# One Mamba block with a mixture of experts on eight cores: the early time steps' dt finished from PSUM, and the routing's small arithmetic moved between engines

## The chip, the cores and the metric

The kernel runs on the 8 NeuronCores of one Trainium2 chip, one launch, no exchange between cores. Each core computes one quarter of the positions of one of the two sequences. The metric is device microseconds of the slowest core; lower is better. Within a core five engines run from their own instruction lists and meet at semaphores: PE (TensorE, matrix products into PSUM), DVE (VectorE), ACT (ScalarE), POOL (GpSimd) and SP (which issues most DMAs).

## The reference, cut to what matters

The input x is 2 x 2048 x 128. It is layer-normed to xn, and two things are added to x: a Mamba block of xn and a mixture of experts of xn.

```
xz = xn @ W_in.T;  u, z = split(xz)                       # 256 channels each
u  = silu(causal_conv4(u) + conv_b)
dt_r, B, C = split(u @ W_x.T)                             # 8, 16, 16 columns
dt = softplus(dt_r @ W_dt.T + b_dt)
h[t] = exp(dt[t] * A) * h[t-1] + dt[t] * u[t] * B[t]      # 256 channels x 16 states
y[t] = sum over states of h[t] * C[t];  y = (y + u * D) * silu(z);  out = y @ W_out.T

scores = sigmoid(xn @ gate_W) * route_scale               # 8 experts
the two largest scores of a token, divided by their sum, weigh two experts
expert e: gelu(xn @ W1[e] + b1[e]) @ W2[e] + b2[e];  a shared expert is always added
```

Softplus is computed as max(v, 0) + ln(1 + exp(-|v|)), with v the product with W_dt. Sigmoid is computed as 1 / (1 + exp(-v)).

## The kernel before, in words

A core owns 512 positions (the "own" columns). The state that enters them is approximated from a window of columns just before, as long as the state's decay needs: 600 columns for the slowest of the 16 states, 56 for the fastest. The last 112 columns ahead of the own ones are the "near" columns; the 488 before these are the "early" columns (`DEEPER`, width `DW`), which only the five slowest states need. An 8-column halo and spare rows aside, every wide instruction works on 128 partitions: channels, in two halves h = 0 and 1.

**The main loop** has 32 steps, `k = 0 .. 31`, one for each pair of state and half. For each step ACT writes the decay `exp(dt * A)` of 512 columns into a ring (line 764); DVE multiplies dt*u by B, which PE has spread over the partitions into PSUM (line 994), and runs the recurrence with a scan instruction (line 1019); POOL multiplies the result by C (line 687, tile `hc`); PE adds it to y in PSUM with an identity matrix (line 1204, `state_sum`). DVE's input terms are done in pairs ahead of even steps. Before steps 0, 8, 16 and 22 DVE also scans the windows of one group of states (lines 1004 and 1009), which gives the entering state.

**Everything else is placed into these steps by tables**: `PE_AT`, `ACT_AT`, `DVE_AT` and `POOL_AT` (lines 109 to 113) name the step at which an engine issues a piece of side work. Each engine issues strictly in the order written, so a wait holds back everything behind it on that engine. The side work that matters here:

- *dt of the early columns.* PE projects x_dbl at step 2 (`x_dbl`), ACT copies it out at its step 10 (line 769), PE projects dt of both halves at step 4 (line 1104, into the banks `pre_bank` and `post_bank`). At its step 13 ACT takes, for each half, |v| into `soft` (line 780) and max(v, 0) into `relu` (line 781, which also frees the bank), then exp and ln over both halves (lines 783 and 785). At step 9 DVE adds `relu` and `soft` over 976 columns into dt (line 1051). POOL waits for that at step 10 for dt*u (line 586), ACT at step 17 for the decays of the last window group (line 748).
- *The routing.* PE computes the logits; ACT takes exp(-v) at step 4 (line 837). DVE then runs seven parts after the scans of steps 5 to 11: add 1 (880), reciprocal (884), times the scale (886), the largest scores (889), their places (892), three comparisons and sums (894 to 896), a reciprocal of the sum (898). POOL finishes the gates in seven parts from step 12 on (lines 619 to 632), ACT copies them at step 18 (846), PE transposes them at step 14 (1239), ACT drains that at step 19 (807, 808), and PE spreads gates over the hidden units (1250), which DVE applies to the experts at steps 18, 18, 20 and 21 (line 1025).
- *The experts' first layer.* Four products and the shared one (lines 1234 and 1243), which share the two banks `pre_bank` and `post_bank` with the dt projection and with each other, in a fixed order: `ffn0` and `ffn1` are issued at PE's step 7, `ffn2`, `ffn3` and `shared` at its step 10. ACT drains them with gelu in its step 17 between two loads of its function table (lines 797 to 812). `ffn2` waits for the gelu of `ffn0`, and so on.

Of the kernel before, what the change touches and what calls it, by code (L numbers as in the profile page):

```python
# [12 lines left out]
ALU = mybir.AluOpType  # L13
# [18 lines left out]
DC = DI // P  # L32
# [67 lines left out]
def pre(item):  # L100
    return PRE_ITEMS.index(item) + 1
# [4 lines left out]

PE_AT = {'x_dbl': 2, 'dt0': 4, 'dt1': 4, 'ffn0': 7, 'ffn1': 7, 'ffn2': 10, 'ffn3': 10, 'shared': 10, 'gatesT': 14, 'experts': (21, 21, 21, 21)}
ACT_AT = {'window1': 5, 'logits': 4, 'silu': 5, 'x_dbl': 10, 'dt': 13, 'window2': 15, 'gelu': 17, 'gates': 18, 'gatesT': 19, 'window3': 17}  # L110
PE_FIRST = {'gate0': 16, 'gate1': 16, 'gate2': 17, 'gate3': 17}
DVE_AT = {'route': 5, 'dt': 9, 'asked': 30, 'gate': (18, 18, 20, 21)}
POOL_AT = {'window1': 2, 'window2': 5, 'gating': 12, 'dt': 10, 'window3': (11, 13, 14, 16, 17), 'last_c': (22, 24)}
DEEP_ROWS_AT = 4


AGAIN_PRODUCTS = ["xT", "conv0", "conv1", "x_dbl", "dt0", "dt1"]
ROUTE_PARTS, POOL_PARTS = 7, 7


def state_of(k):
# [3 lines left out]
def mamba_moe_kernel(nc, x, early, conv_w, w_dt, late, w_sh, bs1, route_scale, expert_rows_h, out):  # L125
    ctx = ExitStack()
    with ctx:
# [99 lines left out]
        def slots(t, first, n=4):  # L227
# [22 lines left out]
        names = ("zeroed x_near_in0 x_near_in1 x_deep_in weights_in chan_in conv_w_in conv_w_spread conv_w_copied w_dt_in z_in late_in near_rows_out rows_out stored B_deep_in B_near_in0 B_near_in1 "  # L250
                 "consts bn_done mv_done eps_added rstd_done normed xT_done xnT_done xnT_done_dve deep_xnT_done conv_w_done upper_conv_w_done raw_copied tapped pool_tapped zs_done logits_filled logits_drained A_done "
                 "near_filled u_done u_near_done x_dbl_done abs_done exp_done soft_done dt_done dtu_done w_dtu_done "
                 "deep_abs deep_exp deep_soft deep_dt "
                 "exponent_done asked_done flag_counted flag_set w_decay_done w_input_done w_scanned "
                 "BC_high BC_rest BC_mid BC_split split_zeroed pick_cast spread_done dA_done bu_done h_done hc_done hc_used pre_filled pre_drained post_filled post_drained "
                 "diag_done route routed expert_done gates_copied gates_moved "
                 "last_c_gate last_pool_hc last_hc gated last_filled last_done").split()
        S = {name: sem(name) for name in names}
        C_in = [sem("C_in%d" % n) for n in range(C_SLOTS // PAIR)]
# [279 lines left out]
        def _(pool):  # L539
# [114 lines left out]
            window_inputs(0)  # L654
            for k in range(STEPS):
                if k == POOL_AT["dt"]:
                    pool.wait_ge(S["deep_dt"], 1)
                    pool.wait_ge(S["pre_drained"], pre("conv1"))
                    pool.wait_ge(S["post_drained"], post("conv0"))
                    window_dtu(DEEPER, 1)  # L660
                for g in range(1, NEAR_GROUPS):
                    if k == POOL_AT["window%d" % g]:
                        pool.wait_ge(S["B_near_in1"], 16)
                        window_inputs(g)
                deep = [s for s, at in zip(GROUPS[DEEP], POOL_AT["window3"]) if at == k]
                if deep:
                    pool.wait_ge(S["w_dtu_done"], 2)
                    pool.wait_ge(S["B_deep_in"], 16 * DEEP_STATES)
                    window_inputs(DEEP, deep)
                n = k // DC  # L670
                if k == POOL_AT["last_c"][0]:
                    pool.wait_ge(S["w_scanned"], DC + len(GROUPS) - 1)
                    gate_last_c(0)

                pool.wait_ge(S["h_done"], k + 1)
                if k % (DC * PAIR) == 0:
                    pool.wait_ge(C_in[n % C_SLOTS // PAIR], 16 * (n // C_SLOTS + 1))
                if k >= HC_SLOTS:
                    pool.wait_ge(S["hc_used"], k + 1 - HC_SLOTS)
                if k == STEPS - DC:  # L680
                    pool.wait_ge(S["last_c_gate"], DC)
                    for half in range(HALVES):
                        cols = slice(half * T // HALVES, (half + 1) * T // HALVES)
                        pool.tensor_tensor(hc[:, k % HC_SLOTS, cols], ring[:, k % RING, cols], soft[:, 0, cols],
                                           ALU.mult).then_inc(S["last_pool_hc"], 1)
                    break
                pool.tensor_tensor(hc[:, k % HC_SLOTS, :], ring[:, k % RING, :], C_all[:, n % C_SLOTS, :], ALU.mult).then_inc(S["hc_done"], 1)  # L687
                gating_parts(k)
                if k == POOL_AT["last_c"][1]:
                    gate_last_c(1)  # L690
# [3 lines left out]
        def _(act):  # L694
# [79 lines left out]
            def deep_softplus():  # L774

                act.wait_ge(S["dt_done"], 1 + DC)
                for h in range(DC):
                    bank, filled, drained, n = place("dt%d" % h)
                    act.wait_ge(filled, n)
                    act.activation(soft[:, h, 0:DW], bank[:, 0:DW], ACT.Abs).then_inc(S["deep_abs"], 1)  # L780
                    act.activation(relu[:, h, 0:DW], bank[:, 0:DW], ACT.Relu).then_inc(drained, 1)
                act.wait_ge(S["deep_abs"], DC)
                act.activation(soft[:, :, 0:DW], soft[:, :, 0:DW], ACT.Exp, scale=-1.0).then_inc(S["deep_exp"], 1)
                act.wait_ge(S["deep_exp"], 1)
                act.activation(soft[:, :, 0:DW], soft[:, :, 0:DW], ACT.Ln, bias=1.0).then_inc(S["deep_soft"], 1)
# [42 lines left out]
            for k in range(2, STEPS):  # L828
                for g in range(1, len(GROUPS)):
                    if k == ACT_AT["window%d" % g]:  # L830
                        if g == DEEP:
                            act.wait_ge(S["deep_dt"], 1)
                        for h in range(DC):
                            window_decays(g, h)
                if k == ACT_AT["logits"]:
                    act.wait_ge(S["logits_filled"], 1)
                    act.activation(score.rearrange("p n e -> p (n e)"), y[1][:, 0:TT * NE], ACT.Exp, scale=-1.0).then_inc(S["logits_drained"], 1)
                if k == ACT_AT["silu"]:
                    silus()
                if k == ACT_AT["x_dbl"]:  # L840
                    deep_x_dbl()
                if k == ACT_AT["dt"]:
                    deep_softplus()
                if k == ACT_AT["gates"]:
                    act.wait_ge(S["routed"], POOL_PARTS)
                    act.activation(gates_c[:, :, 0:NE + 1], gates[:, :, :], ACT.Copy)
                    act.activation(gates_c[:, :, GP:GK], split[:, :, :, :].rearrange("p n s e -> p n (s e)"),
                                   ACT.Copy).then_inc(S["gates_copied"], 1)
                if k == ACT_AT["gelu"]:
                    gelus()  # L850
                if k == ACT_AT["gatesT"]:
                    drain(("gatesT",))
                decay(k)
# [4 lines left out]
        def _(dve):  # L858
# [13 lines left out]
            def routing(part):  # L872
# [2 lines left out]
                    return t[:, :, n:n + 1].broadcast_to([P, TT, NE])  # L875

                if part == 0:
                    dve.wait_ge(S["logits_drained"], 1)
                    dve.wait_ge(S["late_in"], 16 * N_LATE)
                    last = dve.tensor_scalar(score, score, 1.0, None, ALU.add)  # L880
                else:
                    dve.wait_ge(S["route"], part)
                if part == 1:
                    last = dve.reciprocal(score, score)
                elif part == 2:
                    last = dve.tensor_scalar(score, score, scale_s[:, 0:1], None, ALU.mult)
                elif part == 3:
                    for n in range(TT):
                        last = dve.max(top[:, n, :], score[:, n, :])
                elif part == 4:  # L890
                    for n in range(TT):
                        last = dve.max_index(top_at[:, n, :], top[:, n, :], score[:, n, :])
                elif part == 5:
                    dve.tensor_tensor(picked, number[:, :, :], of(top_at, 0), ALU.is_equal)
                    dve.tensor_tensor(wsum[:, :], top[:, :, 0], top[:, :, 1], ALU.add)
                    last = dve.tensor_tensor(picked2, number[:, :, :], of(top_at, 1), ALU.is_equal)
                elif part == 6:
                    last = dve.reciprocal(wsum[:, :], wsum[:, :])
                last.then_inc(S["route"], 1)

# [132 lines left out]
            for k in range(STEPS):  # L1033
# [9 lines left out]
                if k == DVE_AT["asked"]:  # L1043
                    compare_exponents()
                scan(k)
                part = k - DVE_AT["route"]
                if 0 <= part < ROUTE_PARTS:
                    routing(part)
                if k == DVE_AT["dt"]:
                    dve.wait_ge(S["deep_soft"], 1)  # L1050
                    dve.tensor_tensor(dt[:, :, DEEPER], relu[:, :, 0:DW], soft[:, :, 0:DW], ALU.add).then_inc(S["deep_dt"], 1)  # L1051
                for e, at in enumerate(DVE_AT["gate"]):
                    if at == k:
                        apply_gate(e)
# [301 lines left out]
```

## Time and profile before

| | us |
|---|---|
| time, median of three runs | 114.9 (113.91 to 115.59) |
| the profiled execution's own time | 114.18 |
| its span on the slowest core (core 1) | 112.4 |
| span of the fastest core | 109.6 |
| DVE busy on core 1 | 95.5 (85%) |
| PE busy on core 1 | 89.6 (80%) |
| POOL busy on core 1 | 72.5 (65%) |
| ACT busy on core 1 | 72.4 (64%) |

The profile is one execution; its time stands 0.7 us below the median of the runs. The span is measured on the core from its first to its last instruction, and the 1.8 us between it and the time lie around the kernel's instructions. Busy time counts an instruction from its start to its end, and consecutive instructions of one engine overlap a little, so that what an instruction costs its engine is read from its start to the start of the next one. All rows below are of core 1, the slowest, where no other core is named; time zero is the start of the core's span.

### The profile page before, as it was taken

How to read it: one execution, taken by the hardware profiler on the slowest of the kernel's cores; microseconds unless marked ns; L12 is line 12 of the kernel's file. 1: busy time of each engine (PE TensorE's matmuls, PEld its weight loads, DVE VectorE, ACT ScalarE, POOL GpSimd, SP SyncE). 2: the span in 40 equal slices, each digit the busy share in tenths (PEclk: the TensorE clock that was granted, in tenths of full speed). 3: DMA queues.
4: the chain of work that ended last, by engine and by line, in shares of the span. 5: the costliest groups of instructions: out<-in, count | busy, mean ns of one | idle time of the engine just before them, and what ended most of it. 6: DMA issues, size and time to landing. Idle time of an engine off the chain costs nothing.

```text
span 112.4 us, 1151 instructions; the slowest of 8 cores (109.6 to 112.4 us)
## 1 busy us (share of the span) xinstructions
PE 89.6 (80%) x261; PEld 40.0 (36%) x261; DVE 95.5 (85%) x151; ACT 72.4 (64%) x177; POOL 72.5 (65%) x102
## 2 busy tenths in 40 slices
PE   3999999988799869995098992963999819987870
PEld 2434444533353223341042431311448812322750
DVE  0364594885999999999999999999999999999950
ACT  0403318799999995899999681899700599990000
POOL 4070696727606989917697999999930487966500
PEclk9999599999999999999859999995589995899999
DMA  1778000005699000179991500320000000000012
GB/s 28 228 133 277 19 0 0 3 16 107 176 183 325 4 0 0 10 96 122 195 377 32 176 0 0 106 81 0 0 0 0 6 0 0 6 0 0 0 38 70
DMA packets 6071, 7.90 MB, mean 70 GB/s; under 512 B 2092, under 2 KB 3587, under 8 KB 6060
## 3 DMA queue, kind: packets, MB, share of 16 engines
q1 hardware_dynamic: 5752, 7.39, 26.9%
q10 hardware_dynamic: 308, 0.39, 1.1%
q14 instruction: 8, 0.07, 0.2%
q8 instruction: 3, 0.05, 0.2%
HBM read 7.47 MB, written 0.31 MB: 69 GB/s over the span
## 4 chain that ended last, share of the span: by engine, by line
DVE 34%; issue 29%; PE 21%; ACT 9%; POOL 3%; DVEq 0%; POOLq 0%
DVE w_decay L1009 9%; DVE bu L994 9%; DVE ring L1019 7%; PE bu L1123 5%; PE bu L1081 4%; PE y L1204 3%; ACT ring L764 3%; POOL hc L687 2%; ACT w_decay L748 2%; DVE dt L1051 2%; PE bu L1140 2%; DVE x_tok L869 1%; PE pre_bank L1285 1%; PE bu L1126 1%; DVE hid L1025 1%
## 5 line engine op out<-in xcount | busy, mean ns | idle before, releaser
L687 POOL TENSOR_TENSOR hc<-ring,C_all 128x512 f32<-128x512 f32 x30 | 38.8, 1309 | 10.5 <-DVE ring L1019 10.4
L1204 PE MATMUL y<-hc,early_s 128*128 128x512 f32 x60 | 35.4, 697 | 6.4 <-POOL hc L687 6.1
L1019 DVE TENSOR_TENSOR_SCAN ring<-ring,w_decay,bu 128x512 f32<-128x512 f32 x32 | 39.6, 1262 | 0.1
L764 ACT ACTIVATE ring<-dt,early_s 128x512 f32<-128x512 f32 x32 | 20.7, 709 | 0.2 <-POOL hc L687 0.2
L994 DVE TENSOR_TENSOR bu<-dtu,spread 128x512 f32<-128x512 f32 x32 | 20.3, 679 | 0.0
L1204 PEld LDWEIGHTS y<-hc,early_s 128*128 128x128 f32 x60 | 12.4, 221 | 20.5 <-POOL hc L687 14.2
L757 ACT ACTIVATE w_input<-dt,early_s 128x76 f32<-128x76 f32 (+7 forms) x32 | 12.7, 403 | 7.6 <-DVE w_decay L1009 7.6
L1096 PE MATMUL spread<-split_BC,pick 128*128 128x512 bf16 x16 | 6.7, 428 | 9.1 <-DVE bu L994 8.4
L748 ACT ACTIVATE w_decay<-dt,early_s 128x56 f32<-128x56 f32 (+7 forms) x32 | 10.2, 399 | 0.1
L1009 DVE TENSOR_TENSOR_SCAN w_decay<-w_decay,w_input 128x616 f32<-128x616 f32 (+2 forms) x3 | 9.9, 3315 | 0.0
L1096 PEld LDWEIGHTS spread<-split_BC,pick 128*128 128x128 bf16 x16 | 1.6, 103 | 19.4 <-DVE bu L994 16.7
L1123 PE MATMUL bu<-gates_c 128*88 128x352 f32 x10 | 6.0, 782 | 1.8 <-POOL one_col L544 1.8
L595 POOL TENSOR_TENSOR w_input<-w_dtu,B_deep 128x264 f32<-128x264 f32 (+4 forms) x5 | 6.9, 1378 | 0.0
L610 POOL TENSOR_TENSOR soft<-zs,C_all 128x512 f32<-128x512 f32 x2 | 2.6, 1294 | 6.0 <-DVE w_decay L1009 6.0
L757 ACT ACTIVATION_READ_ACCUMULATOR w_input<-dt,early_s 128x1 f32 x32 | 6.1, 191 | 0.0
L861 DVE BATCH_NORM_STATS2 bn<-x_tok 128x6 f32<-128x128 f32 x9 | 2.0, 279 | 4.7 <-DMA x_tok<-x 4.7
L602 POOL TENSOR_TENSOR w_input<-w_dtu,B_near 128x224 f32<-128x224 f32 (+2 forms) x6 | 5.1, 868 | 1.1 <-DMA B_near<-BC_rows 1.1
L586 POOL TENSOR_TENSOR w_dtu<-dt,u 128x224 f32<-128x224 f32 (+1 forms) x2 | 2.9, 1456 | 3.8 <-DVE dt L961 2.7
L562 POOL TENSOR_SCALAR e_rows_sb<-soft,early_s 128x112 f32<-128x112 f32 x4 | 2.6, 656 | 4.2 <-ACT soft L708 4.2
L702 ACT ACTIVATE conv_w_all<-pre_bank 128x512 f32<-128x512 f32 x1 | 0.6, 598 | 5.8 <-PE pre_bank L1126 5.8
L1081 PE MATMUL bu<-xnT,w_conv 128*128 128x512 f32 x8 | 4.2, 666 | 0.0
L1123 PEld LDWEIGHTS bu<-gates_c 128*88 128x88 f32 x10 | 2.5, 262 | 4.4 <-issue 2.6
(185 smaller groups left out, 148.2 us busy)
## 6 DMA issues: line engine op xcount, KB each, us to landing
C_all<-BC_rows SPq DMA_DIRECT2D x8, 512.0 KB, 9.4
late_s<-late SPq DMA_DIRECT2D x1, 704.0 KB
B_near<-BC_rows SPq DMA_DIRECT2D x1, 392.0 KB, 8.0
B_deep<-BC_rows SPq DMA_DIRECT2D x1, 300.0 KB, 5.5
x_tok<-x SPq DMA_DIRECT2D x1, 256.0 KB, 5.4
out<-x_tok SPq DMA_DIRECT2D x2, 128.0 KB, 2.5
B_near<-BC_rows SPq DMA_DIRECT2D x1, 224.0 KB, 4.9
early_s<-early ACTq DMA_DIRECT2D x1, 192.0 KB, 4.2
```

Source lines behind the costliest of these rows:

```text
L595: pool.tensor_tensor(both(w_input, DEEP)[:, :, at:at + WIN[s]], w_dtu[:, :, win], b.broadcast_to([P, DC, WIN[s]]), ALU.mult).then_inc(S["w ...
L687: pool.tensor_tensor(hc[:, k % HC_SLOTS, :], ring[:, k % RING, :], C_all[:, n % C_SLOTS, :], ALU.mult).then_inc(S["hc_done"], 1)
L748: ins = act.activation(window(w_decay, h, s), dt[:, h, OWN0 - WIN[s]:OWN0], ACT.Exp, scale=A[:, h * NS + s:h * NS + s + 1])
L757: act.activation(window(w_input, h, s), dt[:, h, OWN0 - WIN[s]:OWN0], ACT.Copy, scale=A[:, h * NS + s:h * NS + s + 1], accum_out=exponent[ ...
L764: act.activation(ring[:, k % RING, :], dt[:, h, OWN], ACT.Exp, scale=A[:, h * NS + s:h * NS + s + 1]).then_inc(S["dA_done"], 1)
L994: dve.tensor_tensor(bu[h][:, :], dtu[:, h, :], spread[n % 2][:, :], ALU.mult).then_inc(S["bu_done"], 1)
L1009: dve.tensor_tensor_scan(states, states, w_input[:, DC * G_AT[g]:DC * G_AT[g + 1]], 0.0, ALU.mult, ALU.add).then_inc(S["w_scanned"], 1)
L1019: dve.tensor_tensor_scan(ring[:, k % RING, :], ring[:, k % RING, :], bu[h][:, :], enters, ALU.mult, ALU.add).then_inc(S["h_done"], 1)
L1081: return pe.matmul(dst, w_conv[:, k, h * P:(h + 1) * P], xnT[:, cols.start - HALO + k:cols.stop - HALO + k], start=(k == 0), stop=(k == KC ...
L1096: pe.matmul(spread[n % 2][:, :], pick[:, n:n + 1].broadcast_to([P, P]), split_BC[:, :], start=True, stop=True).then_inc(S["spread_done"], 1)
L1123: pe.matmul(bu[0][0:GK, 0:TT * GK], gates_c[:, 0, :], gates_c[:, :, :].rearrange("p n g -> p (n g)"), start=True, stop=True)
L1204: pe.matmul(y[k % DC][:, :], ident, hc[:, k % HC_SLOTS, :], start=False, stop=False, skip_group_check=True).then_inc(S["hc_used"], 1)
```

## The change

Three things are edited, and with them the places in the step tables.

- *dt of the early columns.* ACT no longer writes `relu`. DVE, still at step 9, computes max(v, 0) + soft straight from the PSUM banks, in one instruction for each half of 488 columns, and each frees its bank. POOL's dt*u (step 10) and ACT's last window decays (step 17) wait for the two banks' counts instead of the count that is dropped. Since the banks are freed later, `ffn0` and `ffn1` move from PE's step 7 to step 10, ahead of `ffn2`, `ffn3` and `shared`.
- *The routing.* The addition of 1 and the multiplication by the scale go to ACT as two Copy activations, the first right behind the exp at step 4, the second at ACT's step 9 behind a wait for DVE's reciprocal. DVE keeps five parts, at steps 5, 7, 8, 9 and 10: reciprocal, largest scores, places, comparisons, reciprocal of the sum.
- *The gates.* ACT's copy of the gates and its drain of the transposed gates move from steps 18 and 19 to 20 and 21.

```diff
-PE_AT = {'x_dbl': 2, 'dt0': 4, 'dt1': 4, 'ffn0': 7, 'ffn1': 7, 'ffn2': 10, 'ffn3': 10, 'shared': 10, ...}
-ACT_AT = {'window1': 5, 'logits': 4, 'silu': 5, 'x_dbl': 10, 'dt': 13, ..., 'gates': 18, 'gatesT': 19, 'window3': 17}
+PE_AT = {'x_dbl': 2, 'dt0': 4, 'dt1': 4, 'ffn0': 10, 'ffn1': 10, 'ffn2': 10, 'ffn3': 10, 'shared': 10, ...}
+ACT_AT = {'window1': 5, 'logits': 4, 'scale': 9, 'silu': 5, 'x_dbl': 10, 'dt': 13, ..., 'gates': 20, 'gatesT': 21, 'window3': 17}
-DVE_AT = {'route': 5, 'dt': 9, ...}
+DVE_AT = {'route': (5, 7, 8, 9, 10), 'dt': 9, ...}
-ROUTE_PARTS, POOL_PARTS = 7, 7
+ROUTE_PARTS, POOL_PARTS = 5, 7
@@ POOL
                 if k == POOL_AT["dt"]:
-                    pool.wait_ge(S["deep_dt"], 1)
-                    pool.wait_ge(S["pre_drained"], pre("conv1"))
-                    pool.wait_ge(S["post_drained"], post("conv0"))
+                    pool.wait_ge(S["pre_drained"], pre("dt0"))
+                    pool.wait_ge(S["post_drained"], post("dt1"))
                     window_dtu(DEEPER, 1)
@@ ACT, deep_softplus
                     act.activation(soft[:, h, 0:DW], bank[:, 0:DW], ACT.Abs).then_inc(S["deep_abs"], 1)
-                    act.activation(relu[:, h, 0:DW], bank[:, 0:DW], ACT.Relu).then_inc(drained, 1)
@@ ACT, the loop
                         if g == DEEP:
-                            act.wait_ge(S["deep_dt"], 1)
+                            act.wait_ge(S["pre_drained"], pre("dt0"))
+                            act.wait_ge(S["post_drained"], post("dt1"))
                 if k == ACT_AT["logits"]:
                     act.activation(score..., y[1][:, 0:TT * NE], ACT.Exp, scale=-1.0).then_inc(S["logits_drained"], 1)
+                    act.wait_ge(S["logits_drained"], 1)
+                    act.activation(score, score, ACT.Copy, bias=1.0).then_inc(S["score_ready"], 1)
+                if k == ACT_AT["scale"]:
+                    act.wait_ge(S["route"], 1)
+                    act.wait_ge(S["late_in"], 16 * N_LATE)
+                    act.activation(score, score, ACT.Copy, scale=scale_s[:, 0:1]).then_inc(S["score_ready"], 1)
@@ DVE, routing
                 if part == 0:
-                    dve.wait_ge(S["logits_drained"], 1)
-                    dve.wait_ge(S["late_in"], 16 * N_LATE)
-                    last = dve.tensor_scalar(score, score, 1.0, None, ALU.add)
+                    dve.wait_ge(S["score_ready"], 1)
+                    last = dve.reciprocal(score, score)
                 else:
                     dve.wait_ge(S["route"], part)
                 if part == 1:
-                    last = dve.reciprocal(score, score)
-                elif part == 2:
-                    last = dve.tensor_scalar(score, score, scale_s[:, 0:1], None, ALU.mult)
-                elif part == 3:
+                    dve.wait_ge(S["score_ready"], 2)
                     for n in range(TT):
                         last = dve.max(top[:, n, :], score[:, n, :])
...
@@ DVE, the loop
                 if k == DVE_AT["dt"]:
                     dve.wait_ge(S["deep_soft"], 1)
-                    dve.tensor_tensor(dt[:, :, DEEPER], relu[:, :, 0:DW], soft[:, :, 0:DW], ALU.add).then_inc(S["deep_dt"], 1)
+                    for h in range(DC):
+                        bank, filled, drained, n = place("dt%d" % h)
+                        dve.scalar_tensor_tensor(dt[:, h, DEEPER], bank[:, 0:DW], 0.0, soft[:, h, 0:DW], ALU.max, ALU.add).then_inc(drained, 1)
```

## Rows read from the trace of the kernel before

**Rows 1.** Span of the slowest core and the mean TensorE clock granted to it.

```profile
core 1: 112.4 us, clock 0.924
```

**Rows 2.** Core 1's stretches: busy us (instructions) of PE, PEld, DVE, ACT, POOL; clock, DMA.

```profile
31.00:102.00 71.00, 55.97 (x154) 23.36 (x154) 70.89 (x91) 56.15 (x143) 53.84 (x49) 0.90 0.28 68
```

**Rows 3.** Timeline of DVE: start, us, instruction; routing, dt and their neighbours.

```profile
42.66 0.30 DVE L880 TENSOR_SCALAR route_sb<-route_sb 128x32 f32<-128x32 f32 x1
42.88 1.28 DVE L994 TENSOR_TENSOR bu<-dtu,spread 128x512 f32<-128x512 f32 x2
...
46.61 0.52 DVE L886 TENSOR_SCALAR route_sb<-route_sb,scale_s 128x32 f32<-128x32 f32 x1
47.05 1.28 DVE L994 TENSOR_TENSOR bu<-dtu,spread 128x512 f32<-128x512 f32 x2
...
52.88 1.92 DVE L1051 TENSOR_TENSOR dt<-relu,soft 128x976 f32<-128x976 f32 x1
54.72 1.28 DVE L994 TENSOR_TENSOR bu<-dtu,spread 128x512 f32<-128x512 f32 x2
...
57.11 0.16 DVE L894 TENSOR_TENSOR route_sb<-number,top_at 128x32 f32<-128x32 int32 x1
...
57.27 0.18 DVE L896 TENSOR_TENSOR route_sb<-number,top_at 128x32 f32<-128x32 int32 x1
57.37 1.27 DVE L1019 TENSOR_TENSOR_SCAN ring<-ring,w_decay,bu 128x512 f32<-128x512 f32 x1
```

**Rows 4.** Timeline of DVE: PSUM with SBUF operands, alone and in a stream.

```profile
27.87 0.69 DVE L961 SCALAR_TENSOR_TENSOR dt<-pre_bank,soft 128x512 f32<-128x512 f32 x1
...
73.30 0.66 DVE L1025 TENSOR_TENSOR hid<-hid,post_bank 128x512 f32<-128x512 f32 x1
73.87 0.68 DVE L1025 TENSOR_TENSOR hid<-hid,pre_bank 128x512 f32<-128x512 f32 x1
```

**Rows 5.** Timeline of POOL; in brackets the idle time before and its releaser.

```profile
52.50 1.26 POOL L687 TENSOR_TENSOR hc<-ring,C_all 128x512 f32<-128x512 f32 x1 [0.17 <-DVE ring L1019]
54.88 2.25 POOL L586 TENSOR_TENSOR w_dtu<-dt,u 128x976 f32<-128x976 f32 x1 [1.11 <-DVE dt L1051]
57.26 1.31 POOL L687 TENSOR_TENSOR hc<-ring,C_all 128x512 f32<-128x512 f32 x1
```

**Rows 6.** Timeline of ACT: the logits, early x_dbl, the gates, a run of decays.

```profile
32.45 0.17 ACT L837 ACTIVATE route_sb<-y 128x32 f32<-128x32 f32 x1
...
43.49 0.42 ACT L769 ACTIVATE x_dbl<-post_bank,early_s 41x88 f32<-41x88 f32 x1 [1.25 <-PE post_bank L1090]
...
69.81 0.24 ACT L846 ACTIVATE gates_c<-gates 128x36 f32<-128x36 f32 x1 [2.82 <-POOL split L632]
...
72.46 7.46 ACT L764 ACTIVATE ring<-dt,early_s 128x512 f32<-128x512 f32 x12
```

**Rows 7.** Timeline of PE: the first layer, the idle stretch, the gates.

```profile
51.18 1.02 PE L1234 MATMUL pre_bank<-xnT,late_s 128*128 128x512 f32 x2
56.06 0.61 PE L1096 MATMUL spread<-split_BC,pick 128*128 128x512 bf16 x1 [3.86 <-DVE bu L994]
...
61.21 1.13 PE L1234 MATMUL post_bank<-xnT,late_s 128*128 128x512 f32 x2
...
63.12 1.12 PE L1243 MATMUL post_bank<-xnT,late_s 128*128 128x512 f32 x2
...
70.60 0.60 PE L1239 MATMUL post_bank<-early_s,gates_c 128*88 128x128 f32 x4
...
72.58 0.38 PE L1250 MATMUL post_bank<-gates_bf,expert_bf 24*128 24x512 bf16 x1
```

**Rows 8.** Timeline of PE on core 2: state sums of steps 8 and 9.

```profile
56.12 3.62 PE L1204 MATMUL y<-hc,early_s 128*128 128x512 f32 x4
```

**Rows 9.** Core 2's stretches, columns as in rows 2.

```profile
60.00:61.00 1.00, 1.00 (x3) 0.47 (x2) 1.00 (x2) 0.99 (x3) 0.36 (x2) 0.50 0.00 0
```

**Rows 10.** Core 0's DVE waits from 30 to 104 us: total, times, longest.

```profile
DVE hid L1025 <- PE post_bank L1250: 1.0, 1, 1.0
```

More of the change, by code:

```diff
@@ L105, in post @@
     return POST_ITEMS.index(item) + 1
-PE_AT = {'x_dbl': 2, 'dt0': 4, 'dt1': 4, 'ffn0': 7, 'ffn1': 7, 'ffn2': 10, 'ffn3': 10, 'shared': 10, 'gatesT': 14, 'experts': (21, 21, 21, 21)}
-ACT_AT = {'window1': 5, 'logits': 4, 'silu': 5, 'x_dbl': 10, 'dt': 13, 'window2': 15, 'gelu': 17, 'gates': 18, 'gatesT': 19, 'window3': 17}
+PE_AT = {'x_dbl': 2, 'dt0': 4, 'dt1': 4, 'ffn0': 10, 'ffn1': 10, 'ffn2': 10, 'ffn3': 10, 'shared': 10, 'gatesT': 14, 'experts': (21, 21, 21, 21)}
+ACT_AT = {'window1': 5, 'logits': 4, 'scale': 9, 'silu': 5, 'x_dbl': 10, 'dt': 13, 'window2': 15, 'gelu': 17, 'gates': 20, 'gatesT': 21, 'window3': 17}
 PE_FIRST = {'gate0': 16, 'gate1': 16, 'gate2': 17, 'gate3': 17}
-DVE_AT = {'route': 5, 'dt': 9, 'asked': 30, 'gate': (18, 18, 20, 21)}
+DVE_AT = {'route': (5, 7, 8, 9, 10), 'dt': 9, 'asked': 30, 'gate': (18, 18, 20, 21)}
 POOL_AT = {'window1': 2, 'window2': 5, 'gating': 12, 'dt': 10, 'window3': (11, 13, 14, 16, 17), 'last_c': (22, 24)}
@@ L252, in mamba_moe_kernel @@
                  "near_filled u_done u_near_done x_dbl_done abs_done exp_done soft_done dt_done dtu_done w_dtu_done "
-                 "deep_abs deep_exp deep_soft deep_dt "
+                 "deep_abs deep_exp deep_soft "
                  "exponent_done asked_done flag_counted flag_set w_decay_done w_input_done w_scanned "
                  "BC_high BC_rest BC_mid BC_split split_zeroed pick_cast spread_done dA_done bu_done h_done hc_done hc_used pre_filled pre_drained post_filled post_drained "
-                 "diag_done route routed expert_done gates_copied gates_moved "
+                 "diag_done score_ready route routed expert_done gates_copied gates_moved "
                  "last_c_gate last_pool_hc last_hc gated last_filled last_done").split()
@@ L883, in routing @@
                 if part == 1:
-                    last = dve.reciprocal(score, score)
-                elif part == 2:
-                    last = dve.tensor_scalar(score, score, scale_s[:, 0:1], None, ALU.mult)
-                elif part == 3:
+                    dve.wait_ge(S["score_ready"], 2)
                     for n in range(TT):
                         last = dve.max(top[:, n, :], score[:, n, :])
-                elif part == 4:
+                elif part == 2:
                     for n in range(TT):
                         last = dve.max_index(top_at[:, n, :], top[:, n, :], score[:, n, :])
-                elif part == 5:
+                elif part == 3:
                     dve.tensor_tensor(picked, number[:, :, :], of(top_at, 0), ALU.is_equal)
@@ L896, in routing @@
                     last = dve.tensor_tensor(picked2, number[:, :, :], of(top_at, 1), ALU.is_equal)
-                elif part == 6:
+                elif part == 4:
                     last = dve.reciprocal(wsum[:, :], wsum[:, :])
@@ L1045, in _ @@
                 scan(k)
-                part = k - DVE_AT["route"]
-                if 0 <= part < ROUTE_PARTS:
-                    routing(part)
+                if k in DVE_AT["route"]:
+                    routing(DVE_AT["route"].index(k))
                 if k == DVE_AT["dt"]:
                     dve.wait_ge(S["deep_soft"], 1)
-                    dve.tensor_tensor(dt[:, :, DEEPER], relu[:, :, 0:DW], soft[:, :, 0:DW], ALU.add).then_inc(S["deep_dt"], 1)
+                    for h in range(DC):
+                        bank, filled, drained, n = place("dt%d" % h)
+                        dve.scalar_tensor_tensor(dt[:, h, DEEPER], bank[:, 0:DW], 0.0, soft[:, h, 0:DW], ALU.max, ALU.add).then_inc(drained, 1)
                 for e, at in enumerate(DVE_AT["gate"]):
```

## Prediction

> **What bounds the kernel now.** The table of cores comes first: core 1 is the slowest, at 112.4 us [rows 1], and it is the core followed here. The page's busy shares put DVE on top, but they are averages, so the next view is the stretch of the main loop: of the 71.00 us from 31 to 102, DVE is busy 70.89, PE 55.97, ACT 56.15 and POOL 53.84 [rows 2]. DVE has no gap to lose or win there: whatever leaves its list shortens this stretch one for one, unless another engine then makes it wait. The timelines of the other engines show how near each is to that. POOL runs behind DVE, waiting for its scans and for dt [rows 5]; PE idles 3.86 us for DVE's input terms [rows 7]; ACT waits 2.82 us for POOL's last routing part [rows 6]. These waits are what the change can draw on.
>
> **DVE, term by term.** An instruction costs its engine the time to the next one's start.
> - Adding 1 goes: 42.88 - 42.66 = 0.22 us [rows 3].
> - The scale goes: 47.05 - 46.61 = 0.44 us [rows 3].
> - The sum over 976 columns goes: 54.72 - 52.88 = 1.84 us [rows 3].
> - Two instructions of 488 columns, one operand in PSUM, come. This exact form in a stream is not in the trace. The nearest row below is another operation on the same operands' places, 73.87 - 73.30 = 0.57 us for 512 columns [rows 4]; the nearest above is the same operation standing alone, 0.69 us to its end [rows 4]. The pair here has no dependence between its halves and independent work behind it, so I take the first, scaled by 488/512: 2 x 0.55 = 1.10, rounded up to 1.12 us. Ends: 1.10 to 1.38.
> - The other routing parts only change steps: reciprocal, maxima, places and comparisons cost between scans what they cost now.
>
> The sum is 0.22 + 0.44 + 1.84 - 1.12 = 1.38 us (1.12 to 1.40).
>
> Why is the old sum so dear, 1.92 us for 976 columns? It starts 0.38 us after POOL's product hc at 52.50, whose 1.26 us end at 53.76 [rows 5], and the rest from there to 54.80 is 1.04 us, about what 976 columns should take. Both instructions read two operands from SBUF. So 0.8 us of it look like blocking, and the new form, with one operand in PSUM, should be free of that: the 0.57 us rows of L1025 stand in a stretch where POOL is working too. Even without this reading the price of the new pair is that of the rows.
>
> **What DVE's gain reaches.** The comparisons move ahead of the dt work at step 9, so dt starts only 0.40 us earlier and ends 1.12 us earlier; the full 1.38 is there at step 11. POOL waits 1.11 us for dt [rows 5], so its dt*u starts earlier by as much as dt ends earlier, and it meets DVE's scans again a step or two later; from there POOL moves with DVE.
>
> **ACT.** Two Copies of 32 columns come, bounded below by nothing and above by the 0.24 us of the 36-column copy [rows 6]; I take the exp's 0.17 us [rows 6] plus 0.1 for the wait on its own exp. The second Copy waits for DVE's reciprocal, which takes the place of the addition and ends near 42.66 + 0.30 = 43.0 [rows 3]. ACT would be there one decay (0.62 us) before the 42.24 at which it begins to wait for x_dbl, plus the first Copy: near 41.9. It stands about 1.1 us with decay 9 and x_dbl behind it. But x_dbl already waits 1.25 us, to 43.49 [rows 6]; it goes to about 43.9. PE's dt projections come behind other work of PE and do not notice; SP's transfer of B's early rows starts 0.4 us later, and I cost that at nothing because POOL uses it only behind dt*u, past 57 us [rows 5]; the cover gone, POOL would stand there by the part that is late. The two dropped relus (about 0.5 us each) are mostly lost in waiting for the second dt projection. The decays for steps up to 8 are computed before the new wait and lie microseconds ahead of DVE's scans.
>
> **PE, the part that can spoil it.** `ffn0` and `ffn1` leave a place where PE was free (the second starts at 51.18, [rows 7]) for step 10, whose start DVE's input terms release. One product costs (63.12 - 61.21)/2 = 0.95 us [rows 7]. The block, which now begins at 61.21 with 0.1 of it a wait for a gelu, begins about 61.1 - 1.38 = 59.75 and holds five: it ends at 64.5, against 63.12 + 0.95 = 64.07 now. So it is 0.4 us later while all else is 1.38 earlier: 1.8 us of slack used. ACT's gelus and second table load follow the block. In front of the gates' copy ACT now has two more decays, 2 x 7.46/12 = 1.24 us [rows 6]. Together 3.04 us against the 2.82 it waits today: it comes 0.2 us late. The next steps have room: the copy, two instructions from 69.81 on, is done near 70.2 and the transpose starts at 70.60 [rows 6, 7], 0.4 spare; and `gate0` starts at 72.58, ends 0.38 later, and DVE takes it at 73.30 [rows 4, 7], 0.34 spare. So at full clock the experts' gates are just in time, and only just. What moves the gates' copy behind decays 18 and 19 also means that these decays no longer wait for POOL.
>
> **The sum.** Profiled execution 114.18 - 1.38 = 112.8. Against the median of the runs, 114.9 (0.7 above the profiled one), the same gain gives 113.5 us, which is the forecast.
>
> **Rivals.**
> - *The gates come late (PE's clock).* PE's idle stretch before step 8 grows: without the two products it begins near 50 and ends at 56.06 - 1.12, almost 5 us against 3.86 [rows 7]. After such a stretch the granted clock falls to its low level, 1.2 GHz: on core 2 it still stood at 0.50 at 60 us [rows 9], and four passes took 3.62 us there [rows 8] where they take 1.9 at full clock. If the sums of steps 8 to 10 run so, the block of five starts 0.75 to 1.65 us later; less the spare 0.5, DVE waits 0.25 to 1.15 us for `gate0`. That such a wait exists is on core 0, 1.0 us [rows 10]. Time: 113.8 to 114.7. For: the longer idle stretch. Against: the slowest of eight cores must be hit, and most cores are back at full clock before.
> - *Slower: the low clock holds through all five products.* Place: the same block. Price: three sums and five products at about 1.9 instead of 0.95 us put its end near 70.8, 6.3 us late, 5.8 after the spare; net 114.9 - 1.38 + 5.8 = 119.3 us. It turns the change into a loss once the block is 1.9 us late, that is, two of the five products at the low level beyond the forecast. Against: the low level came in behind PE's idle stretch, and from 55 us on PE has work without a gap. No row of before shows a low level that outlasts such work by more than a few us.
> - *A new lock at step 9.* The three comparisons, with two SBUF operands each, move from step 10 to step 9, where hc of step 9 starts when scan 9 ends [rows 5]. If hc gets in between, DVE stands for up to 1.26 us, and the gain shrinks to 0.1: 114.8 us. The Trainium skill, SBUF — State Buffer, "Who interferes with whom", says that a VectorE instruction with two SBUF inputs and a GpSimd instruction that reads SBUF exclude each other and that the first to issue blocks the other; by that rule this rival is real. Against it, from rows: at step 10 the same pattern stands today, hc at 57.26 against the third comparison at 57.27; the three take 57.37 - 57.11 = 0.26 us and hc 1.31 instead of 1.26 [rows 3, 5], so it is POOL that gives way, and so on all eight cores.
> - *The edit does nothing for the end.* DVE would have to be off the path; 0.11 us of idle time in 71 [rows 2] speaks against it, and the time would be 114.9.
>
> **How the numbers follow.** Forecast 0.52; gates late 0.25; slower by the clock 0.07; lock 0.08; nothing 0.08. The forecast's terms give 113.5 to 113.8; the late gates reach to 114.7, the lock and the empty edit to 114.9; single runs of before lie 1.0 us below and 0.7 above their median. So the range is 112.5 to 115.0; what is left out is the low-clock loss and the scatter's ends. A measurement of this kernel tells about 2% from no change. Faster by over 2% needs under 112.6, which the sum alone does not reach: 0.15, from scatter and from the profiled execution being lower than the median. Slower by over 2%: the clock rival and little else, 0.07. Within 2%: 0.78.
>
> **What would show it.** Right: no 1.84 us sum at step 9 but two instructions of about 0.55; no `gate0` wait on DVE; the last scan about 1.4 us earlier counted from the first. Wrong: DVE idle ahead of step 18, waiting for PE or ACT; comparisons that last over 0.3 us; a first-layer block of passes at the low clock; PE or POOL late at steps 11 to 14.

## The result and the profile after

The changed kernel takes 113.5 us (median of five runs, 113.2 to 114.55) against 114.64 us (five runs, 113.91 to 115.59) for the kernel before: a ratio of 0.9889, 95% interval 0.9843 to 0.9935. The ratio is taken over the fast runs, without the one of 114.55 us (cores 2 and 3 at a granted clock of 0.81 and 0.79), so it is not the quotient of the medians. That is a gain of 1.1%, clear of zero and smaller than the 2% that counts as faster.

Single runs scatter by more than the effect, and within one run the spans of the cores differ because a core's first scan of the main loop starts anywhere from 30.4 to 33.4 us, in both kernels. A far sharper measure is the **loop**: from the start of DVE's scan of step 0 to the end of its scan of step 31. On the core of [rows 1] it is 106.68 - 33.24 = 73.44 us, and on cores 2 to 5 73.45 to 73.48; core 0 has 73.72 (it waits 1.0 us for `gate0`, [rows 10]), cores 6 and 7, at a granted clock of 0.87, 73.65 and 73.68. On the profiled core of the changed kernel, core 2, it is 105.79 - 33.35 = 72.44, and on its other seven cores 72.41 to 72.47. So the change shortens the loop by 1.00 us. The spans of the two profiled cores differ by 0.7 us, since the later first scan (0.11) and the stretch behind the last scan (5.72 before, 5.91 after) give some of it back.

The changed kernel's page, its span and busy times:

```profile
span 111.7 us, 1148 instructions; the slowest of 8 cores (108.6 to 111.7 us)
PE 88.1 (79%) x257; PEld 39.6 (35%) x261; DVE 94.4 (84%) x150; ACT 72.4 (65%) x177; POOL 72.8 (65%) x102
```

DVE is 1.1 us less busy than before and remains the bound. Its timeline (start, duration, instruction), to be laid beside [rows 3]:

```profile
33.35 2.42 DVE L1020 TENSOR_TENSOR_SCAN ring<-ring,w_decay,bu 128x512 f32<-128x512 f32 x2
...
42.77 0.33 DVE L884 RECIPROCAL route_sb<-route_sb 128x32 f32<-128x32 f32 x1
43.02 1.26 DVE L995 TENSOR_TENSOR bu<-dtu,spread 128x512 f32<-128x512 f32 x2
...
48.00 1.73 DVE L1010 TENSOR_TENSOR_SCAN w_decay<-w_decay,w_input 128x616 f32<-128x616 f32 x1
...
52.67 0.17 DVE L895 TENSOR_TENSOR route_sb<-number,top_at 128x32 f32<-128x32 int32 x1
...
52.93 0.66 DVE L1053 SCALAR_TENSOR_TENSOR dt<-pre_bank,soft 128x488 f32<-128x488 f32 x1
53.51 0.66 DVE L1053 SCALAR_TENSOR_TENSOR dt<-post_bank,soft 128x488 f32<-128x488 f32 x1
54.08 1.29 DVE L995 TENSOR_TENSOR bu<-dtu,spread 128x512 f32<-128x512 f32 x2
...
80.66 6.89 DVE L1010 TENSOR_TENSOR_SCAN w_decay<-w_decay,w_input 128x2834 f32<-128x2834 f32 x1
...
104.52 1.27 DVE L1020 TENSOR_TENSOR_SCAN ring<-ring,w_decay,bu 128x512 f32<-128x512 f32 x1
```

The dt work costs 54.08 - 52.93 = 1.15 us instead of 1.84. The reader should stop at the row of 48.00: the window scan ahead of step 8, 616 columns, takes 1.73 us. Before it took 1.43, and nothing in the diff touches it. Core 1 of the kernel before, DVE and POOL:

```profile
48.24 1.43 DVE L1009 TENSOR_TENSOR_SCAN w_decay<-w_decay,w_input 128x616 f32<-128x616 f32 x1
44.60 3.72 POOL L687 TENSOR_TENSOR hc<-ring,C_all 128x512 f32<-128x512 f32 x3
```

The POOL of the changed kernel's core 2:

```profile
44.70 3.73 POOL L686 TENSOR_TENSOR hc<-ring,C_all 128x512 f32<-128x512 f32 x3
...
52.84 1.32 POOL L686 TENSOR_TENSOR hc<-ring,C_all 128x512 f32<-128x512 f32 x1 [0.46 <-DVE ring L1020]
54.31 2.26 POOL L586 TENSOR_TENSOR w_dtu<-dt,u 128x976 f32<-128x976 f32 x1 [0.16 <-DVE dt L1053]
```

POOL's products hc of steps 5 to 7 end at 48.43, 0.43 us after the window scan began; before they ended at 48.32, 0.08 us after it began. Both read two operands from SBUF. That is the suspicion that the experiments take up: counted from the first scan, DVE now comes 0.35 us earlier to this scan (14.65 instead of 15.00 us), POOL is done no earlier (15.08 us in both), and DVE finds it in the way.

ACT, PE and the granted clock of core 2 of the changed kernel, for the steps of the prediction that lie there:

```profile
43.13 0.32 ACT L842 ACTIVATE route_sb<-route_sb,scale_s 128x32 f32<-128x32 f32 x1 [1.04 <-DVE route_sb L884]
...
67.00 1.95 ACT L763 ACTIVATE ring<-dt,early_s 128x512 f32<-128x512 f32 x3
68.91 0.24 ACT L851 ACTIVATE gates_c<-gates 128x36 f32<-128x36 f32 x1
```

```profile
55.43 0.41 PE L1098 MATMUL spread<-split_BC,pick 128*128 128x512 bf16 x1 [4.92 <-DVE bu L995]
...
60.14 1.02 PE L1236 MATMUL post_bank<-xnT,late_s 128*128 128x512 f32 x2
...
71.67 0.38 PE L1252 MATMUL post_bank<-gates_bf,expert_bf 24*128 24x512 bf16 x1
```

Columns of the next fence as in [rows 2]; the clock is the third number from the end:

```profile
56.00:59.00 3.00, 3.00 (x4) 0.68 (x2) 3.00 (x6) 2.98 (x7) 2.94 (x4) 0.50 1.03 394
59.00:62.00 3.00, 3.00 (x9) 1.24 (x8) 3.00 (x4) 1.57 (x2) 2.52 (x4) 0.99 0.42 150
```

And all that its DVE waited for between 30 and 104 us:

```profile
DVE ygT L1031 <- PE y L1206: 0.2, 1, 0.2
```

No wait for `gate0`, on this core or any other. Note what this view does not show: the 0.3 us at the window scan are inside a busy instruction, so neither the waits nor the idle times have them.

### The profile page after: what moved, and what is told of

Same layout as the page of the kernel before. It is cut to its first block, busy times and chain, and to the rows that moved or that the text cites. A ratio compares the mean times of both kernels' runs of the same rounds, so it can differ in the third digit from the quotient of the medians.

```text
span 111.7 us, 1148 instructions; the slowest of 8 cores (108.6 to 111.7 us)
## 1 busy us (share of the span) xinstructions
PE 88.1 (79%) x257; PEld 39.6 (35%) x261; DVE 94.4 (84%) x150; ACT 72.4 (65%) x177; POOL 72.8 (65%) x102
## 4 chain that ended last, share of the span: by engine, by line
issue 29%; POOL 23%; PE 20%; DVE 19%; ACT 4%; POOLq 0%; DVEq 0%
POOL hc L686 16%; PE bu L1125 6%; DVE bu L995 4%; DVE ring L1020 4%; PE bu L1083 4%; POOL w_input L595 3%; POOL soft L610 2%; PE y L1206 2%; DVE w_decay L1010 2%; PE bu L1142 2%; DVE dt L962 1%; DVE x_tok L874 1%; PE pre_bank L1287 1%; DVE dt L1053 1%; PE bu L1128 1%
## 5 line engine op out<-in xcount | busy, mean ns | idle before, releaser
L1098 PE MATMUL spread<-split_BC,pick 128*128 128x512 bf16 x12 | 4.9, 408 | 9.5 <-DVE bu L995 8.8
```

Source lines behind the costliest of these rows:

```text
L1098: pe.matmul(spread[n % 2][:, :], pick[:, n:n + 1].broadcast_to([P, P]), split_BC[:, :], start=True, stop=True).then_inc(S["spread_done"], 1)
```

## The experiments

What is compared is the loop, which agrees within 0.06 us over the cores of one kernel, except where a wait or a lowered clock is named. Experiments 1 to 7 are one profiled execution each.

**1. The dt part alone.**

```diff
 # shortened: the kernel before, with the change's dt part and its waits
-'ffn0': 7, 'ffn1': 7
+'ffn0': 10, 'ffn1': 10
-act.activation(relu...)                              # and the sum relu + soft on DVE
+dve.scalar_tensor_tensor(dt[:, h, DEEPER], bank[:, 0:DW], 0.0, soft[:, h, 0:DW], ALU.max, ALU.add)
```

> The loop is counted from the start of DVE's scan of step 0 to the end of its scan of step 31: 73.45 us before, 72.44 after. Here only the dt part of the change is made (and ffn0, ffn1 at step 10); routing and gates stay as before. Theory (the missing 0.3 us were lost at the window scan ahead of step 8, where DVE now arrives while POOL's hc of step 7 still runs): DVE reaches that scan as late as before, it lasts 1.43 us as before, and the loop loses 1.84 - 1.15 = 0.69 us: 72.76. Rival (the 0.3 us belong to the dt part, for example to PE's longer block or the later dt): the scan is as before but the loop is about 73.05.

Measured: loop 72.74 to 72.77 on cores 4 to 7. (On cores 0 to 3 it is 72.98; their granted clock was 0.81 in this run, and DVE waited 0.4 us for `gate0`.) Core 4's DVE:

```profile
47.92 1.43 DVE L1008 TENSOR_TENSOR_SCAN w_decay<-w_decay,w_input 128x616 f32<-128x616 f32 x1
...
52.56 0.65 DVE L1052 SCALAR_TENSOR_TENSOR dt<-pre_bank,soft 128x488 f32<-128x488 f32 x1
53.12 0.66 DVE L1052 SCALAR_TENSOR_TENSOR dt<-post_bank,soft 128x488 f32<-128x488 f32 x1
```

The scan stays at 1.43 us and the dt part alone is worth its full 0.69 (73.44 - 72.74 = 0.70). The missing 0.3 us do not belong to it.

**2. The routing alone.**

```diff
 # shortened: the kernel before, with the change's routing part
+'scale': 9
-'route': 5
+'route': (5, 7, 8, 9, 10)
-ROUTE_PARTS = 7
+ROUTE_PARTS = 5          # the addition and the scale on ACT
```

> Only the routing part of the change; dt as a sum of relu and soft in SBUF, ffn0 and ffn1 at step 7, gates at steps 18 and 19 as before. Theory (two-operand SBUF instructions of DVE stand until POOL's running instruction ends): the 0.66 us are nearly all eaten, 0.3 at the window scan ahead of step 8 and the rest at the dt sum, which starts nearer to the start of hc of step 9 and waits for its end all the same, longer than 1.92 us: loop 73.3 to 73.45. Rival (the parts add up; the sum is slow for its own sake): loop 73.45 - 0.66 = 72.8, with the dt sum at 1.92 us; with the loss at the window scan alone 73.1.

Measured: loop 72.72 to 72.77 on cores 0 and 4 to 7. Both theories missed: the gain is 0.7, as if the parts added up, but the rows are not those of the rival. Core 4's DVE and POOL:

```profile
47.81 1.73 DVE L1011 TENSOR_TENSOR_SCAN w_decay<-w_decay,w_input 128x616 f32<-128x616 f32 x1
...
52.64 0.19 DVE L898 TENSOR_TENSOR route_sb<-number,top_at 128x32 f32<-128x32 int32 x1
52.74 1.17 DVE L1052 TENSOR_TENSOR dt<-relu,soft 128x976 f32<-128x976 f32 x1
...
65.70 2.03 DVE L1011 TENSOR_TENSOR_SCAN w_decay<-w_decay,w_input 128x678 f32<-128x678 f32 x1
```

```profile
52.65 2.39 POOL L687 TENSOR_TENSOR hc<-ring,C_all 128x512 f32<-128x512 f32 x1 [0.44 <-DVE ring L1021]
...
65.24 1.07 POOL L595 TENSOR_TENSOR w_input<-w_dtu,B_deep 128x416 f32<-128x416 f32 x1
```

The window scan lost 0.3 us as expected. But the old sum, the very instruction that took 1.92 us [rows 3], takes 1.17 here, and POOL's hc of step 9 takes 2.39 instead of 1.26. The three comparisons, now ahead of the sum, also read two SBUF operands; the last of them starts just before hc (52.64 against 52.65), the sum follows without a gap, and it is POOL that stands: hc ends 55.04 - 53.91 = 1.13 us behind the sum. The expectation had the direction of the block wrong because it overlooked who comes first. POOL, 1.1 us late at that product, is still 0.32 us late when DVE comes to the window scan ahead of step 16: its `w_input` ends 66.31 - 33.16 = 33.15 us after the first scan, in the changed kernel 66.18 - 33.35 = 32.83. The scan takes 2.03 us against 1.66 there, and it ends 1.42 us behind that POOL instruction here and 1.44 there. No run moves this pair apart, so that POOL's lateness costs these 0.37 us is read from the rows and not tested. The sum is 0.66 + 0.75 - 0.30 - 0.37 = 0.74, against 0.70 measured. It also says what the PSUM form is worth once the comparisons stand in front of it: nothing on DVE itself (1.15 against 53.83 - 52.74 = 1.09), but the loop of the changed kernel is 72.74 - 72.44 = 0.30 us shorter than this one, about the 0.37 us at that scan. And the parts do not add up: 0.70 and 0.70 alone, 1.00 together.

Cores 2 and 3 of this run show what the prediction feared from PE's clock, though behind another wait than the one that it named. On core 3, whose granted clock was 0.81 on average, PE stood 1.95 us for a gelu, and from 60 us, through three products of the first layer, it stood at the low level (a stretch, columns as in [rows 2]). Its DVE waited (total, times, longest):

```profile
62.00:64.00 2.00, 2.00 (x4) 0.84 (x3) 2.00 (x4) 0.86 (x2) 1.85 (x5) 0.50 0.35 55
```

```profile
DVE ring L1021 <- ACT ring L764: 1.5, 1, 1.5
DVE hid L1027 <- PE post_bank L1251: 0.9, 1, 0.9
```

The late gelus held back the decay of step 18 (1.5 us) and then `gate0` (0.9 us); its loop is 74.74, two microseconds more than on cores 4 to 7. Core 2 has 73.84. Core 1 has 72.86: its clock was full through these products, fell to 0.50 at 68 to 70 us behind 1.88 us in which PE stood for hc, and DVE waited 0.8 us for `gate0`.

**3. POOL out of the way.**

```diff
-POOL_AT = {'window1': 2, 'window2': 5, ...}
+POOL_AT = {'window1': 2, 'window2': 4, ...}
```

> The changed kernel with POOL's inputs of window group 2 at its step 4 instead of 5, where POOL waits 0.55 us for DVE's scan anyway, so that its hc of step 7 ends about 0.45 us earlier. Theory (lock at the window scan): the 616-column scan goes from 1.73 to about 1.43 us and the loop to about 72.14. Rival (the scan is longer for another reason, such as what DVE runs ahead of it): scan 1.73 us, loop 72.44.

Measured: loop 72.11 to 72.16 on all eight cores. Core 6's POOL and DVE:

```profile
45.55 2.50 POOL L686 TENSOR_TENSOR hc<-ring,C_all 128x512 f32<-128x512 f32 x2 [0.16 <-DVE ring L1020]
```

```profile
48.01 1.43 DVE L1010 TENSOR_TENSOR_SCAN w_decay<-w_decay,w_input 128x616 f32<-128x616 f32 x1
```

hc of step 7 ends at 48.05 instead of 48.43, and the scan, which starts at the same place as in the changed kernel, is back at 1.43.

**4. DVE further into the way.**

```diff
-DVE_AT = {'route': (5, 7, 8, 9, 10), ...}
+DVE_AT = {'route': (5, 8, 9, 10, 11), ...}
```

> The changed kernel with the routing's last four parts one step later each (8, 9, 10, 11), so that DVE reaches the window scan ahead of step 8 about 0.27 us earlier still, with the same instructions in all. Theory (lock): it waits that much longer, the scan row grows from 1.73 to about 2.0 us and the loop to about 72.7. Rival (no lock, the order of the small parts is free): scan 1.73 us or 1.43, loop 72.44 or less.

Measured: loop 72.69 to 72.73, scan 2.00 us. Core 3's DVE and POOL:

```profile
47.21 2.01 DVE L1010 TENSOR_TENSOR_SCAN w_decay<-w_decay,w_input 128x616 f32<-128x616 f32 x1
```

```profile
44.20 3.72 POOL L686 TENSOR_TENSOR hc<-ring,C_all 128x512 f32<-128x512 f32 x3
```

The same instructions in another order cost 0.27 us more. The scan ends 49.22 - 47.92 = 1.30 us after POOL's hc, in the changed kernel 49.73 - 48.43 = 1.30 too: the end of POOL's instruction sets the end of DVE's. With 3 and 4, one moving POOL and one moving DVE, the cause of the missing 0.3 us at this scan is shown.

**5. The old sum, out of POOL's way.**

```diff
 # the kernel before; the sum moves from behind scan 9 to ahead of scan 10
-if k == DVE_AT["dt"]:            # behind scan(k)
+if k == DVE_AT["dt"] + 1:        # behind the input terms, ahead of scan(k)
     dve.tensor_tensor(dt[:, :, DEEPER], relu[:, :, 0:DW], soft[:, :, 0:DW], ALU.add)
```

> The kernel before with one edit: DVE issues its 976-column sum of relu and soft behind the two input terms of step 10 instead of right behind the scan of step 9, so that POOL's hc of step 9 is over when it starts. Theory (the sum was dear because it waited for that hc): the row goes from 1.92 to about 1.15 us and the loop from 73.45 to about 72.7, the same gain as with the whole dt part alone (72.74), though the relu, the SBUF operands and the instruction are those of before. POOL gets dt 0.3 us later than before, so that the gates may come late by up to 0.4 us on some cores. Rival (reading two operands from SBUF costs 1.9 ns a column): row 1.92 us, loop 73.45.

Measured: loop 74.87 to 74.92, 1.45 us worse. The sum row did what the theory said, but the loop did not. Core 0's DVE and POOL:

```profile
53.80 1.17 DVE L1047 TENSOR_TENSOR dt<-relu,soft 128x976 f32<-128x976 f32 x1
54.89 1.27 DVE L1019 TENSOR_TENSOR_SCAN ring<-ring,w_decay,bu 128x512 f32<-128x512 f32 x1
56.08 1.27 DVE L894 TENSOR_TENSOR route_sb<-number,top_at 128x32 f32<-128x32 int32 x1
57.27 0.15 DVE L895 TENSOR_TENSOR wsum<-route_sb 128x4 f32<-128x4 f32 x1
57.34 1.26 DVE L896 TENSOR_TENSOR route_sb<-number,top_at 128x32 f32<-128x32 int32 x1
```

```profile
55.05 2.25 POOL L586 TENSOR_TENSOR w_dtu<-dt,u 128x976 f32<-128x976 f32 x1 [1.54 <-DVE dt L1047]
57.25 1.30 POOL L687 TENSOR_TENSOR hc<-ring,C_all 128x512 f32<-128x512 f32 x1
```

1.17 us: the old sum was dear only because it waited for hc. But POOL's dt*u now runs when DVE's three small instructions of 32, 4 and 32 columns come: the first waits for it to end, the third (on cores 2, 3, 5 and 7 the second) waits for the hc behind it, 1.1 us each for instructions of 0.17. That is 2.2 us lost against 0.75 won. This is the lock that the prediction priced for step 9 of the changed kernel, at step 10 of another one, and twice.

**6. The gates' place on ACT.**

```diff
-'gates': 20, 'gatesT': 21
+'gates': 18, 'gatesT': 19
```

> The changed kernel with ACT's copy of the gates and its drain of the transposed gates back at steps 18 and 19. Theory (POOL's last routing part sets when the copy can run, so its place neither gains nor loses): no wait of DVE for a decay, loop 72.44 as with the change. Rival (ACT, standing for the gates, makes the decays of steps 18 and 19 late): DVE waits up to 1 us for a decay, loop 72.5 to 73.4.

Measured: loop 72.42 to 72.45 and no wait of DVE for a decay. Moving them was neutral; at step 18 ACT stands 0.9 to 1.2 us for POOL's last routing part and still serves DVE in time.

**7. The first layer later.**

```diff
-'ffn0': 10, 'ffn1': 10, 'ffn2': 10, 'ffn3': 10, 'shared': 10
+'ffn0': 11, 'ffn1': 11, 'ffn2': 11, 'ffn3': 11, 'shared': 11
```

> The changed kernel with all five products of the experts' first layer one step later, at PE's step 11, which starts the block 0.86 us later. Theory (the gates are just in time, with about 0.3 us spare): DVE waits 0.2 to 0.6 us for gate0, and the loop is 72.45 to 72.9; what it waits may come back at the window scan ahead of step 22, which waits for POOL anyway. Rival (there is room of a microsecond or more): no wait, loop 72.44.

Measured: DVE waits 0.15 to 0.33 us for `gate0` on every core, and the loop is 72.43 to 72.44, unchanged. Core 0's DVE:

```profile
72.28 0.69 DVE L1026 TENSOR_TENSOR hid<-hid,post_bank 128x512 f32<-128x512 f32 x1 [0.15 <-PE post_bank L1252]
...
80.58 6.62 DVE L1010 TENSOR_TENSOR_SCAN w_decay<-w_decay,w_input 128x2834 f32<-128x2834 f32 x1
```

So the gates are indeed just in time, with some 0.3 us spare. And the delay is given back to the last tenth: the window scan ahead of step 22 runs 6.62 us instead of 6.89, since it stands for POOL's running hc in either case. On core 0 of the kernel before, where DVE waited 1.0 us [rows 10], that scan began 0.12 us after POOL's hc had ended (80.26) and ran 6.05 us:

```profile
80.38 6.05 DVE L1009 TENSOR_TENSOR_SCAN w_decay<-w_decay,w_input 128x2834 f32<-128x2834 f32 x1
```

Its loop was only 0.28 longer than core 1's 73.44. The same block thus takes 0.84 us of the changed kernel's scan (6.89 - 6.05), and nearly as much of the kernel before: the largest wait of this kind in the loop was there all along, and neither the change nor experiment 3 touches it.

**8. The third kernel timed.**

> The changed kernel with POOL's inputs of window group 2 at step 4, timed. By the loops of single looks (73.45 before, 72.44 with the change, 72.14 here) it should be 1.3 us below before, a ratio of 0.988 to 0.989, and 0.3 us below the changed kernel, which the scatter of whole runs may hide. If POOL's earlier work costs something elsewhere: the loop 72.14 but the time no better than the change's, 113.5.

Measured: 113.09 us (112.73 to 113.81) against 114.48, a ratio of 0.9896, 95% interval 0.9868 to 0.9925; loop 72.12 to 72.14 on all cores. It is 1.0% faster than the kernel before, clear of zero and below the 2%. Over the changed kernel it gains 0.3 us in the loop; whole runs do not show that, as its ratio is not below the changed kernel's 0.9889 and the two intervals overlap.

## Why the prediction was right, and where it was not

The time, its direction and its size came out: 113.5 us forecast and measured, the gain 1.1 us where 1.38 was summed. Part of the exact hit is luck: the median of before is 114.64 over five runs, not the 114.9 that the forecast started from, and the sum was too high by 0.38 against the loop (0.24 against the medians); the two errors cancel.

- **The terms of DVE.** Right for those that leave and come: the pair costs 1.15 us (1.12 taken, 1.10 to 1.38 as bounds), and the routing's two instructions are gone without making ACT late for anyone. The reading of the old sum as blocked by hc is shown by experiments 2 and 5 (1.17 us when it is not). That the form with one operand in PSUM is free of the block shows in the changed kernel: the pair ran its 0.66 us each from 52.93 to 54.17, while hc ran from 52.84 to 54.16.
- **The step that failed** is the claim that whatever leaves DVE's list shortens the loop one for one unless another engine makes it wait, as it was applied to the routing, whose other parts were to "only change steps". These parts did keep their cost, but the claim was worked out for waits on semaphores and for step 9 only. The window scan ahead of step 8 lost 0.30 us to POOL's hc of step 7, inside its own duration: 0.66 + 0.69 - 0.30 = 1.05, against 1.00 measured; the last 0.05 are not located. Accordingly dt ended only 0.75 us earlier, counted from the first scan, and not 1.12, and the last scan came 1.00 us earlier, not the 1.4 that was named as the sign of being right. The prediction had seen the mechanism in one row and priced it at one place, step 9, and not at the other two-operand instruction that it moved towards POOL.
- **The lock at step 9** did not come: the comparisons took 0.26 us in all and hc 1.32, POOL giving way as at step 10 before. The Trainium skill, SBUF — State Buffer, "Who interferes with whom", says that the first to issue holds the pair of ports shared by the two engines and the other waits it out. The runs agree that either engine can be the one that waits: POOL 1.1 us in experiment 2, DVE twice 1.1 us in experiment 5. In experiment 2 the order of the rows alone does not decide it, as the sum, at 52.74, went ahead of hc, whose row began at 52.65 behind a comparison of 52.64.
- **ACT.** It stood 1.04 us for the reciprocal (1.1 forecast), x_dbl went to 43.97 (43.9), and nobody waited for it. The copy of the gates began at 68.91, just behind POOL's last part (68.64 + 0.24), without an idle time of its own.
- **PE.** The idle stretch grew to 4.92 us and the clock fell to 0.50 behind it, as feared, but it was back at 0.99 in 59 to 62 us, when the block of five began (60.14). `gate0` ended at 72.05 and DVE took it at 72.38: 0.33 us spare, against 0.34 forecast. Experiment 7 confirms it from the other side. That a low clock in the first layer makes the gates late is real, as core 3 of experiment 2 shows: three products ran at 0.50 there, and the run's time does not show it only because that core's first scan came 2.2 us before the slowest core's. The price given for small delays was too high, because up to 0.8 us of them come back at the window scan ahead of step 22.

## What to carry to other kernels

When the bounding engine's list gets shorter, check not only the semaphores that it will now meet early but also, as here between DVE and POOL, each of its instructions that reads two operands from SBUF while another engine's running one does so too: that wait hides in the duration of the row, not in the idle time. The sign is one and the same instruction with two durations, 1.43 and 1.73, or 1.17 and 1.92. The cheapest cure is order: let the instruction off the path run earlier, where its engine waits anyway (0.3 us here for one digit in a table).

## What was not expected of the hardware

- A run of DVE instructions with two SBUF operands kept POOL out for its whole length (experiment 2: hc 2.39 us behind three small instructions and a sum), while the same small ones, coming while POOL had work queued, waited for POOL twice (experiment 5: 1.27, 0.15 and 1.26 us for 32, 4 and 32 columns, on four of the cores 1.27, 1.27 and 0.18).
- The time of step 0's scan differs between cores by 2.0 to 3.3 us, in every kernel and on changing cores; that, more than the loop, decides which core is slowest. Its cause was not looked into.
